# First attention's exponential without a bias column, and the layer-0 products issued one matmul at a time

### What does this kernel compute?

```python
def _L0_attn_ref(x, qW, qb, kW, kb, vW, vb, oW, ob, J):      # 16 heads of 64
    q = quat_norm(quat_linear(x, qW, qb)); k = quat_norm(quat_linear(x, kW, kb)); v = quat_linear(x, vW, vb)
    scores = jnp.einsum('bthd,bshd->bhts', q_, k_) * scale   # scale = 64 ** -0.5
    scores = scores + jnp.mean(jnp.sin(J[:T])) * 0.1         # one constant for all scores
    attn = jax.nn.softmax(scores, axis=-1)
    out = jnp.einsum('bhts,bshd->bthd', attn, v_).reshape(B, T, D)
    return quat_linear(out, oW, ob)

def _L0_ffn_ref(x, weight, bias):                            # 32-wide blocks, fp6 grid
    xq, xs = _mx_quantize(x2); wq, ws = _mx_quantize(w2)
    return (xq * xs) @ (wq * ws).T + bias

x = _layernorm(x + _L0_attn_ref(x, ...)); x = _layernorm(x + _L0_ffn_ref(x, ...))
x = _layernorm(x + _L1_attn_ref(x, ...)); x = _layernorm(x + _L1_ffn_ref(x, ...))
```

### What does the change do?

The exponential of the first attention takes no bias column any more. The constant is put in once, as `exp(constant)` computed at the start into a spare column (`BIASB[:, 59:60]`), and the two sums of each head pair (numerator and denominator) are multiplied by it when they are read out of PSUM: for the 512-wide tiles in place of the two copies, for the 128-wide tile as one operation more on the denominator. The products "o" and "f" of a chunk are issued in 16 parts of one matmul, where they had 8 parts of two. The 16 of "o" keep their steps, two in each even step. The 16 of "f" move from pairs in eight even steps to one in every second, odd step, so behind that step's sums. The steps of quantising, transposes, second layernorm and loads are shifted to fit: the chunks of a tile follow each other every 36 steps, from step 96 on, where it was every 32 from 108 on.

```diff
--- before.py
+++ after.py
@@ -67,21 +67,21 @@
 
 
         put("pool", o, "xb", T, j)
-        for i in range(8):
-            put("pe", o + 2 * i, "o", T, j, i)
+        for i in range(16):
+            put("pe", o + i // 2 * 2, "o", T, j, i)
         put("dve", z, "z1", T, j)
         put("act", z + 5, "r1", T, j)
         put("dve", z + 7, "n1", T, j)
         put("dve", b, "quant", T, j)
         put("pool", b + 8, "xf", T, j)
-        put("pe", b + 12, "t", T, j)
-        put("dve", b + 13, "tev", T, j)
-        for i, f in enumerate((16, 18, 22, 24, 28, 30, 34, 36)):
-            put("pe", b + f, "f", T, j, i)
-        put("dve", b + 38, "z2", T, j)
-        put("act", b + 42, "r2", T, j)
-        put("dve", b + 45, "n2", T, j)
-        put("sp", b + 45, "y2", T, j)
+        put("pe", b + 13, "t", T, j)
+        put("dve", b + 14, "tev", T, j)
+        for i in range(16):
+            put("pe", b + 17 + 2 * i, "f", T, j, i)
+        put("dve", b + 49, "z2", T, j)
+        put("act", b + 54, "r2", T, j)
+        put("dve", b + 57, "n2", T, j)
+        put("sp", b + 57, "y2", T, j)
 
     for k in range(8):
         b = BASE[1] + 6 + 16 * k
@@ -95,16 +95,16 @@
     put("sp", B, "xld", 0, 0)
     chunk(0, 0, B + 28, B + 44, B + 66)
     put("sp", B + 44, "wld", 0, "f")
-    put("sp", B + 105, "wld", 1, "o")
+    put("sp", B + 115, "wld", 1, "o")
     for j in range(4):
-        put("sp", B + 113 if j == 0 else B, "xld", 1, j)
+        put("sp", B + 125 if j == 0 else B, "xld", 1, j)
     for T in range(2, NT):
         B = BASE[T]
         for j in range(4):
-            chunk(T - 1, j, B + (12, 30, 50, 76)[j], B + (28, 46, 71, 92)[j], B + 108 + 32 * j)
-            put("sp", B + 156 + 32 * j, "xld", T, j)
+            chunk(T - 1, j, B + (12, 30, 50, 76)[j], B + (28, 46, 71, 92)[j], B + 96 + 36 * j)
+            put("sp", B + 155 + 36 * j, "xld", T, j)
         put("sp", B + 92, "wld", T - 1, "f")
-        put("sp", B + 241, "wld", T, "o")
+        put("sp", B + 254, "wld", T, "o")
 
     L = NT - 1
     B = BASE[L]
@@ -126,8 +126,8 @@
 
     def last(j, o, z1, n1, q, z2, n2):
         put("pool", NST - 8 + 2 * j, "xb", L, j)
-        for i in range(8):
-            put("pe", o + 0.1 * i, "o", L, j, i)
+        for i in range(16):
+            put("pe", o + 0.05 * i, "o", L, j, i)
         put("dve", z1, "z1", L, j)
         put("act", z1 + 2.6, "r1", L, j)
         put("dve", n1, "n1", L, j)
@@ -135,8 +135,8 @@
         put("pool", q + 8, "xf", L, j)
         put("pe", q + 8.6, "t", L, j)
         put("act", q + 9.2, "tev", L, j)
-        for i in range(8):
-            put("pe", q + 10.4 + 0.1 * i, "f", L, j, i)
+        for i in range(16):
+            put("pe", q + 10.4 + 0.05 * i, "f", L, j, i)
         put("dve", z2, "z2", L, j)
         put("act", z2 + 3, "r2", L, j)
         put("dve", n2, "n2", L, j)
@@ -748,13 +748,13 @@
                                  ).then_inc(*up("prev", T, j, oc))
 
             s.wait_ge(*at("cv"))
+            s.activation(BIASB[:, 59:60], BIASB[:, 63:64], AF.Exp).then_inc(*up("ecv"))
             for m in range(NST):
                 beside(m)
                 s.wait_ge(*at("sc", m))
                 if m >= RING:
                     s.wait_ge(*at("pv", (m - RING) | 1))
-                s.activation(EXPS(m), PB(2 * (m % 2), 0, 1024), AF.Exp, bias=BIASB[:, 63:64], scale=0.125
-                             ).then_inc(*up("exp", m))
+                s.activation(EXPS(m), PB(2 * (m % 2), 0, 1024), AF.Exp, scale=0.125).then_inc(*up("exp", m))
             for it in BP["act"]:
                 if it >= NST:
                     beside(it)
@@ -1022,16 +1022,20 @@
 
             def att_out(T, c):
                 w = TILES[T][1]
-                NM, DN = MQ[:, 0:w], TQ[:, 0:w]
+                NM, DN, ec = MQ[:, 0:w], TQ[:, 0:w], BIASB[:, 59:60]
                 m = BASE[T] + (c + 1) * SPP[T] - 1
+                if not T and not c:
+                    v.wait_ge(*at("ecv"))
                 v.wait_ge(*at("pv", m))
-                v.tensor_copy(NM, PB(6, 0, w)).then_inc(*up("pvn", T, c))
+                v.tensor_scalar(NM, PB(6, 0, w), ec, None, ALU.mult).then_inc(*up("pvn", T, c))
                 if w == 512:
-                    op = v.tensor_copy(DN, PB(7, 0, w))
+                    v.tensor_scalar(DN, PB(7, 0, w), ec, None, ALU.mult).then_inc(*up("pvf", T, c))
+                    v.wait_ge(*at("pvf", T, c))
                 else:
-                    op = v.tensor_reduce(DN, PB(7, 0, 512).rearrange("p (x q) -> p q x", q=w), AX.X, ALU.add)
-                op.then_inc(*up("pvf", T, c))
-                v.wait_ge(*at("pvf", T, c))
+                    v.tensor_reduce(DN, PB(7, 0, 512).rearrange("p (x q) -> p q x", q=w), AX.X, ALU.add
+                                    ).then_inc(*up("pvf", T, c))
+                    v.wait_ge(*at("pvf", T, c))
+                    chain(v.tensor_scalar(DN, DN, ec, None, ALU.mult))
                 chain(v.reciprocal(DN, DN))
                 old = 8 * T + c - 10
                 if T == 2 and c < 2:
@@ -1204,13 +1208,12 @@
 
             def product(name, T, j, i, lhs, weight, done):
 
-                nh = i // 4
-                if i % 4 == 0:
+                nh, ic = i // 8, i % 8
+                if ic == 0:
                     free(4 + nh)
-                for ic in (2 * (i % 4), 2 * (i % 4) + 1):
-                    op = t.matmul(PB(4 + nh, 0, 512), lhs(ic), weight[:, ic * D + nh * 512:ic * D + nh * 512 + 512],
-                                  start=(ic == 0), stop=(ic == 7))
-                if i % 4 == 3:
+                op = t.matmul(PB(4 + nh, 0, 512), lhs(ic), weight[:, ic * D + nh * 512:ic * D + nh * 512 + 512],
+                              start=(ic == 0), stop=(ic == 7))
+                if ic == 7:
                     op.then_inc(*up(name, T, j, nh))
                     bank[4 + nh] = (done, T, j, nh)
```

### What does the profiler show before the change?

How to read it: one execution, slowest core, us unless ns; L and a number is a source line. 1 busy time by engine, 2 the same in 40 slices (tenths; PEclk the granted TensorE clock), 3 DMA queues, 4 the chain that set the end, 5 groups by cost and what they waited for, 6 DMA issues and landing times.

```text
span 2053.7 us, 43415 instructions; the slowest of 8 cores (2044.7 to 2053.7 us)
## 1 busy us (share of the span) xinstructions
PE 1815.6 (88%) x14874; PEld 809.2 (39%) x15022; DVE 1067.1 (52%) x1568; ACT 1616.9 (79%) x2212; POOL 406.4 (20%) x271
## 2 busy tenths in 40 slices
PE   4999998888888989989989989899888799999995
PEld 2444444333222323323223322233345465556553
DVE  5655652476232244622254423464384568888873
ACT  2344339999999999999999999999624677887872
POOL 3000000000001000110000100001010267766775
PEclk9999999999999999999999999999999699999998
DMA  7323211100411010020101112202633301111111
GB/s 103 83 41 73 41 31 56 40 27 6 131 42 60 6 44 22 19 78 4 47 4 37 41 38 42 53 17 61 157 60 75 73 23 43 43 51 45 43 43 42
DMA packets 59731, 100.01 MB, mean 49 GB/s; under 512 B 21489, under 2 KB 42097, under 8 KB 58114
## 3 DMA queue, kind: packets, MB, share of 16 engines
q1 hardware_dynamic: 37010, 66.72, 10.0%
q0 software_dynamic: 22512, 30.51, 8.7%
HBM read 88.86 MB, written 22.02 MB: 54 GB/s over the span
## 4 chain that ended last, share of the span: by engine, by line
ACT 43%; PE 31%; issue 16%; DVE 6%; POOL 1%; DMA 1%; ACTq 1%; DVEq 0%; POOLq 0%
ACT TE L756 40%; PE PALL L1155 13%; PE PALL L1295 7%; PE PALL L1262 2%; PE PALL L1332 2%; PE PALL L1342 1%; PE PALL L1211 1%; PE PALL L1313 1%; DMA TE<-XF 1%; DVE SMALL L1102 1%; DVE TY L1089 1%; ACTq L755 1%; POOL TY L679 1%; PE PALL L1377 1%; DVE TY L1035 1%
## 5 line engine op out<-in xcount | busy, mean ns | idle before, releaser
L756 ACT ACTIVATE TE<-PALL,BIASB 128x1024 bf16<-128x1024 f32 x1088 | 1131.9, 1112 | 22.1 <-PE PALL L1168 11.9
L1168 PE MATMUL PALL<-TE,TY 64*128 64x512 bf16 (+1 forms) x2560 | 425.6, 351 | 117.0 <-ACT TE L756 115.7
L1184 PE MATMUL PALL<-TE,TY 128*64 128x512 bf16 (+1 forms) x2560 | 339.1, 357 | 0.7 <-ACT TE L756 0.7
L1193 PE MATMUL PALL<-TE,TY 128*64 128x512 bf16 x2176 | 325.7, 379 | 0.0
L1168 PEld LDWEIGHTS PALL<-TE,TY 64*128 64x128 bf16 x2560 | 123.0, 93 | 513.0 <-issue 511.5
L1028 DVE COPY TY<-PALL 128x512 f32<-128x512 f32 (+1 forms) x40 | 24.5, 612 | 345.3 <-PE PALL L1193 345.3
L771 ACT ACTIVATE TY<-PALL,SMALL 128x384 bf16<-128x384 f32 x272 | 155.9, 584 | 48.1 <-DVE SMALL L1063 47.5
L703 ACT ACTIVATE TX<-PALL,BIASB 128x512 f32<-128x512 f32 (+1 forms) x104 | 66.2, 658 | 148.4 <-PE PALL L1155 147.0
L611 POOL TENSOR_TENSOR TX<-TX 128x1024 f32<-128x1024 f32 x17 | 40.0, 2356 | 657.1 <-DVE TY L954 657.1
L1155 PE MATMUL PALL<-TE 128*128 128x512 bf16 (+1 forms) x692 | 143.9, 368 | 21.5 <-DMA TE<-XF 20.8
L1193 PEld LDWEIGHTS PALL<-TE,TY 128*64 128x64 bf16 x2176 | 120.3, 110 | 107.4 <-issue 7.3
(11 more groups left out here) (136 smaller groups left out, 2277.3 us busy)
## 6 DMA issues: line engine op xcount, KB each, us to landing
TE<-WOD SPq DMA_DIRECT2D x5, 2048.0 KB, 8.1
TX<-XST SPq DMA_DIRECT2D x17, 512.0 KB, 3.4
TY<-Y2SP POOLq DMA_DIRECT2D x17, 512.0 KB, 3.5
YOUT<-TY SPq DMA_DIRECT2D x17, 512.0 KB, 2.6
TE<-FWD SPq DMA_DIRECT2D x4, 2048.0 KB, 9.7
Y2SP<-TY SPq DMA_DIRECT2D x17, 256.0 KB, 2.0
TE<-XF POOLq DMA_DIRECT2D x8, 512.0 KB, 10.2
TY<-XF POOLq DMA_DIRECT2D x8, 512.0 KB, 9.4
```

Source lines behind the costliest of these rows:

```text
L756: s.activation(EXPS(m), PB(2 * (m % 2), 0, 1024), AF.Exp, bias=BIASB[:, 63:64], scale=0.125).then_inc(*up("exp", m))
L1168: op = t.matmul(PB(2 * (m % 2) + hh, x * w, w), KB(c, (s * k + x) * 128, 128, 64 * hh, 64), QB(c, 0, w, 64 * hh, 64), start=True, stop=Tru ...
L1184: t.matmul(PB(6, 0, w)[64 * hh:64 * hh + 64, :], VB((s + d) * k + x, (2 * c + hh) * 64, 64), EXPS(m + d)[:, hh * 512 + x * w:hh * 512 + x ...
L1193: op = t.matmul(PB(7, 0, 512)[64 * hh:64 * hh + 64, :], ONEB, EXPS(m + d)[:, hh * 512:hh * 512 + 512], start=(first and d == 0), stop=(las ...
```

### How long did it take before?

| | us |
|---|---|
| time, median of 3 runs (lowest to highest) | 2055.51 (2052.45 to 2056.11) |
| profiled execution, slowest core | 2053.7 |
| spans of the eight cores in it | 2044.7 to 2053.7 |
| PE busy / weight loads (PEld) | 1815.6 (88%) / 809.2 |
| ACT busy | 1616.9 (79%) |
| DVE busy | 1067.1 (52%) |
| POOL busy | 406.4 (20%) |
| layer-0 exponentials, L756, 1088 of them | 1131.9 |

### What happened to the run time?

Slower: a run takes 0.81% more time than it did.

The changed kernel took 2069.26 and 2074.72 us against 2055.81 us (median) before: ratio 1.0081, 95% interval 1.0064 to 1.0098, so 13 to 19 us slower. Two more of its four runs, and some of the runs further down, fell into a slower state in which the cores of one die show a lower clock; they are left out everywhere, so one kernel further down has a single run and no interval.

A forecast was written before the change was run, and what follows sets the result against it. ScalarE's exponentials paced the first attention, with TensorE to set the pace where it has products. Savings of 42 and 29 us, less about 7 and some 5 us, gave 59 us less: 1996 us, between 1968 and 2024.

The forecast's parts named there:

- The exponential gets 0.09 us cheaper: First attention, ScalarE: without the bias column each of the 1088 exponentials takes about 0.09 us less.
- 1.90 us for a pair of exponentials: First attention, ScalarE: two exponentials without the column take 1.90 us, against 2.08 us with it.
- TensorE's work in a pair of steps against ScalarE's: First attention: TensorE sets the pace where it has products; 208 pairs with one FFN matmul take 1.94 us, saving 29 us.
- Plain pairs at 1.90 us: First attention: about 232 of 544 pairs have no products and save 0.18 us each, 42 us.
- 0.4 us of slack of TensorE: First attention before the change: in an even step TensorE works 0.39 us, then waits 0.41 us for ScalarE's exponentials.
- The multiplications on VectorE replace copies and are hidden: Read-out of the sums on VectorE: multiplications take the place of copies and add no time.
- The strongest case against: First attention: column read already hidden, spacing stays near 1.04 us, late FFN and reload delay output products; 2065 us; slower 0.04.
- the forecast's 59 us: Whole kernel: the summed saving, all on the path, since what follows the first attention's loop only starts earlier.
- The 104 pairs with two output products: First attention: these pairs stay at 2.17 us, set by TensorE, and lose about 7 us as the slack behind them goes.

### Why was the prediction wrong?

The main cause: the new order of steps (each FFN matmul behind the sums of an odd step, the chunks' quantising earlier) costs 45 to 51 us, more than the 32 us that the exponential without its bias column gives. With the column taken out alone the kernel took 2023.7 us (ratio 0.9844), with the new order alone 2103.6 us (1.0235), with both, as changed, 2069 to 2075 us (1.0081). Putting the FFN matmuls one by one into even steps and the chunks four steps later, with all else as changed, gave 2026.9 us (0.9858), so these two places are the cost. The forecast was 1996 us, between 1968 and 2024.

- **The exponential gets 0.09 us cheaper: right.** 1112 ns became 1022 ns, and the 1088 of them were busy for 91 us less. The Trainium skill, "ScalarE: Activation LUTs", section "What ACT_TABLE_LOAD costs", gives about 93 ns for each operand that points to a column; the trace agrees, with 90 ns. Back to back they even start 0.12 us sooner: every 0.92 us without the column and every 1.04 us with it. The forecast had 0.95 us, since it read the busy time of 34 short activations by their number (559 ns) as the distance of neighbours, though they run in twos, 1.10 us for two of 0.60. Its 1.90 us for a pair of exponentials should have been 1.84; nothing came of it, as the busy time of ScalarE did not set the pace.
- **TensorE's work in a pair of steps against ScalarE's: the step that failed.** The forecast compared two sums of busy time, 1.94 us for a pair with one FFN matmul and 1.90 us for the two exponentials, and took the larger. But the matmul was put behind the sums of an odd step, and there it lies on a chain through both engines, for n odd: the exponential of step n - 2 frees the PSUM bank (1.02 us), the scores of step n are issued 0.14 us later, the sums follow (1.31 us to the next scores), and the exponential of step n + 1 starts 0.55 us after its scores are issued. That is 3.02 us from one exponential's start to that of the third after it, where three exponentials need 2.75 us, and 3.34 us with the FFN matmul in it (0.32 us). The fourth starts 0.92 us behind the third, which gives 3.94 and 4.26 us for four steps, just what the traces show without and with FFN matmuls; the forecast had 3.88 us with them. One step later, behind the scores of a step without sums, the same matmul is off that chain: there the steps went at 0.985 us and no longer at 1.065, with TensorE busy all the time, and the kernel took 2050.3 us (one run). Over 208 pairs the misjudged term is 40 us (0.19 us each).
- **Plain pairs at 1.90 us: mis-sized.** They took 1.97 us, since the same chain binds there without any product; this is read from the rows, and no run tried it. With the column, the exponential was 1.11 us long and the chain, by the same sum, 3.11 us, against 3 x 1.04 us of ScalarE: the kernel before was at both limits at once, and what looked like 0.4 us of slack of TensorE was the time in which its scores waited for the bank. In the kernel with the column taken out alone, of 95 us of exponentials taken away in the old order, 64 us came back as ScalarE's waits for scores. Over 232 pairs the misjudged term is 16 us (0.07 us each).
- **"The multiplications on VectorE replace copies and are hidden": true, but the wrong thing to look at.** The read-out became 0.06 us longer (0.69 to 0.75 us). What counted was the order on VectorE: the quantising of a tile's first chunk (10.5 us) had moved from 11 steps behind the read-out of a head pair's sums to one step ahead of it. TensorE needs these banks for the next pair's sums, and it stood still for 5 to 6 us, three times. The strongest case against, as forecast, named late products and a late reload; it did not name this. With the chunks four steps later the waits fell from 19.1 to 2.1 us and the kernel became 15 to 21 us faster.
- **The clock** was no term of the forecast. In stretches of 5 us it fell to 0.50 or 0.51 of full speed with each of these waits, was back at 0.97 or more within 10 us of the wait's end, and stayed at 1.00 when the waits were gone. The Trainium skill, "TensorE: Matmul & The Clock Gate", section "What's actually happening", says that the gate follows how busy TensorE has been of late; the trace agrees.

The terms as they turned out: the forecast's 59 us, less 40, 16 and 15 to 21 us, is 12 to 18 us slower; 13 to 19 us were measured. That they meet so closely is partly luck, since the 40 and the 16 us are the pace of one stretch each times the number of pairs. By the starts of all exponentials in the traces (median of the eight cores), the 208 pairs with an FFN matmul took 450 us as changed, 2.16 us each and not 2.13, and 425 us with the matmul in even steps, so that this shift gave 25 us and not the 33 that the two stretches promise. And the loop of the kernel before took 1153 us from its first exponential to its last, 2.12 us a pair, where the forecast counted with 2.08. The 104 pairs with two output products took about 2.17 us before and after, as forecast; whether they would gain from another place was not tried.

### What carries over to other kernels?

Where two engines hand double-buffered PSUM banks to each other, busy times per step do not tell the pace: follow one buffer round (consumer's instruction, release to issue, what the producer does before the next fill, fill to start) and compare with as many of the consumer's instructions; work beside the loop belongs in the part of the order that is off that round. When a period of extra work is changed (here 32 steps to 36), look at the phase of each long instruction against each wait that frees a buffer, on every engine and not only on the one that was being relieved. And time the parts of such a change apart: the cheaper instruction alone was worth 32 us here.

### What did the runs show of the hardware?

- Back-to-back exponentials of 128 x 1024 out of PSUM without a bias column started every 0.92 us (3.77 us for four of 1.02 us), an overlap of 0.10 us; with the column they were 1112 ns long and started about every 1.04 us.
- From the issue of two score matmuls to the start of the exponential that reads them passed 0.55 us (924.42 to 924.97), of which the matmuls' own record has 0.39 us; from the end of an exponential to the issue of the scores that waited for it 0.14 us.
- TensorE's clock was at 0.51 of full speed in the 5 us that hold the end of a 5.14 us wait, at 0.80 in the next 5 us and at 1.00 after that. Four matmuls of 128 x 512 took 1.06 us in the first of these stretches and 0.62 us at the full clock.
- The read-out of one PSUM bank of 128 x 512 f32 on VectorE took 0.69 us as a copy and 0.75 us as a multiplication by a column.
